# Loading the first input rows ahead of the weights in a decoder layer

### Which function is being tuned?

```python
x = x + mixer(layernorm(x))

def mixer(x, ...):
    proj = einsum('blh,ph->blp', x, in_proj_w)          # 512 -> 2 x 1024
    h_in, gate = split(proj, 2)
    hc = causal_conv(h_in.T, conv_w, 4 taps)
    u = silu(hc + conv_b)
    ts, Bm, Cm = split(einsum('bli,pi->blp', u, x_proj_w))
    dt = softplus(ts @ dt_proj_w.T + dt_proj_b)
    dA, dBx = exp(dt * -exp(A_log)), dt * u * Bm
    h = scan(dA, dBx)                                    # along the 128 steps
    y = (einsum(h, Cm) + D * u) * silu(gate)
    return y @ out_proj_w.T
```

### What does the change do?

SyncE issues the identity (which TensorE's transposes need), x of group 0 and two pieces of the projection weight first, then the two convolution weights with a semaphore of their own, then the other 21 weights. The setup work on ScalarE, TensorE and VectorE, with its wait for the weights, moves from the start of each program to the place in the first iteration ahead of the first use of such a weight.

```diff
@@ -140,7 +140,7 @@
         ps = stack.enter_context(nc.psum_tensor("ps", [P, 8, 512], F32))
 
 
-        w_loaded = sem("w_loaded")
+        w_loaded, ident_in, conv_in = sem("w_loaded"), sem("ident_in"), sem("conv_in")
         x_in, xres_in, x_out, enc_in = sem("x_in"), sem("xres_in"), sem("x_out"), sem("enc_in")
         win_in = [sem(f"win_in_{k}") for k in range(2)]
         const_done, setup_done, a_exp = sem("const_done"), sem("setup_done"), sem("a_exp")
@@ -173,11 +173,11 @@
         U0 = RING
         NSMALL = 6 + 2 * GB
 
-        resident = [(conv_w, conv_w_d), (conv_b, conv_b_d), (w_xt, w_xt_d),
+        resident = [(w_xt, w_xt_d),
                     (w_xbc, w_xbc_d), (w_dt, w_dt_d), (dt_b, dt_b_d), (a_neg, a_log_d), (d_skip, d_skip_d),
                     (w_outp, w_outp_d), (w_qk, w_qk_d), (b_qk, b_qk_d), (w_v, w_v_d), (b_v, b_v_d),
                     (w_o, w_o_d), (w_ct, w_ct_d), (b_ct, b_ct_d), (w_router, w_router_d),
-                    (w_down, w_down_d), (w_up, w_up_d), (ident, ident_d), (ident_bf, ident_bf_d), (ident4, ident4_d),
+                    (w_down, w_down_d), (w_up, w_up_d), (ident_bf, ident_bf_d), (ident4, ident4_d),
                     (band, band_d), (iota, iota_d)]
         ALL_W = 16 * len(resident)
 
@@ -239,9 +239,6 @@
 
         @block.sync
         def _(sp):
-            for dst, src in resident:
-                sp.dma_start(dst[:], src).then_inc(w_loaded, 16)
-
             def rows(dram, g):
                 return dram[bass.ds(g * GB, GB)].rearrange("b t h -> t b h")
 
@@ -265,9 +262,18 @@
                     reached(sp, ln_aggr["e"], i)
                 sp.dma_start(L.enc, ctx_d[i]).then_inc(L.enc_in, 16)
 
+            sp.dma_start(ident[:], ident_d).then_inc(ident_in, 16)
+            sp.dma_start(x_new[:], rows(x_d, 0)).then_inc(x_in, 16)
+            piece(1, 0)
+            piece(0, 1)
+            for dst, src in ((conv_w, conv_w_d), (conv_b, conv_b_d)):
+                sp.dma_start(dst[:], src).then_inc(conv_in, 16)
+            for dst, src in resident:
+                sp.dma_start(dst[:], src).then_inc(w_loaded, 16)
+
             def iteration(g, cur, nxt, p1, p2):
                 j = g + 1
-                if nxt:
+                if nxt and cur:
                     reached(sp, xt_ps["a"], j * 2)
                     sp.dma_start(x_new[:], rows(x_d, j)).then_inc(x_in, 16)
                     reached(sp, gin_ps, j * NQ - 1)
@@ -530,14 +536,18 @@
         @block.scalar
         def _(act):
 
-            act.wait_ge(w_loaded, ALL_W)
-            nc.scalar.activation(a_neg[:], a_neg[:], ACT.Exp).then_inc(a_exp, 1)
-            act.wait_ge(bo_ps, 1)
-            nc.scalar.copy(w_o[0:32, 0, :], ps[0:32, 0, 0:P]).then_inc(bo_done, 1)
-            act.wait_ge(bo_done, 1)
-            act.wait_ge(setup_done, 2)
-            act.wait_ge(da_zeroed, 1)
             act.wait_ge(const_done, 4)
+
+            def weights():
+                act.wait_ge(w_loaded, ALL_W)
+                nc.scalar.activation(a_neg[:], a_neg[:], ACT.Exp).then_inc(a_exp, 1)
+                act.wait_ge(bo_ps, 1)
+                nc.scalar.copy(w_o[0:32, 0, :], ps[0:32, 0, 0:P]).then_inc(bo_done, 1)
+                act.wait_ge(bo_done, 1)
+
+            def weights_made():
+                act.wait_ge(setup_done, 2)
+                act.wait_ge(da_zeroed, 1)
 
             def bank_free(g, kind, n):
 
@@ -1036,6 +1046,7 @@
                 x_norm(j, 1)
                 x_copy(j, 0)
                 x_copy(j, 1)
+                act.wait_ge(conv_in, 32)
                 tap3(j, 0)
                 tap3(j, 1)
                 gate_raw(j, 0)
@@ -1046,11 +1057,13 @@
                 u_silu(j, 1)
                 u_silu(j, 2)
                 u_silu(j, 3)
+                weights()
                 ts_copy(j)
                 gate_silu(j, 0)
                 step_size(j, 0)
                 step_size(j, 1)
                 bc_rows(j)
+                weights_made()
                 soft_exp(j, 0)
                 soft_one(j, 0)
                 soft_ln(j, 0)
@@ -1134,12 +1147,16 @@
 
         @block.tensor
         def _(pe):
-            pe.wait_ge(w_loaded, ALL_W)
-
-            nc.tensor.matmul(ps[0:32, 0, 0:P], b_v[:, 0, :], w_o[:, 0, :], start=True, stop=False)
-            nc.tensor.matmul(ps[0:32, 0, 0:P], b_v[:, 1, :], w_o[:, 1, :], start=False, stop=True).then_inc(bo_ps, 1)
-            pe.wait_ge(bo_done, 1)
+            pe.wait_ge(ident_in, 16)
             pe.wait_ge(att_zero, 3)
+
+            def weights():
+                pe.wait_ge(w_loaded, ALL_W)
+                nc.tensor.matmul(ps[0:32, 0, 0:P], b_v[:, 0, :], w_o[:, 0, :], start=True, stop=False)
+                nc.tensor.matmul(ps[0:32, 0, 0:P], b_v[:, 1, :], w_o[:, 1, :], start=False, stop=True).then_inc(bo_ps, 1)
+
+            def weights_made():
+                pe.wait_ge(bo_done, 1)
 
             def transposed_x(g, k, cur, p1):
 
@@ -1724,16 +1743,17 @@
 
         @block.vector
         def _(dve):
-            dve.wait_ge(a_exp, 1)
             dve.wait_ge(const_done, 4)
-            nc.vector.tensor_scalar(a_neg[:], a_neg[:], -1.0, None, ALU.mult).then_inc(setup_done, 1)
-
-            nc.vector.tensor_scalar(b_qk[:, 0:NJ], b_qk[:, 0:NJ], 0.25, None, ALU.mult).then_inc(setup_done, 1)
-            dve.wait_ge(bo_done, 1)
-            nc.vector.memset(ps[:, 0:DAR, :].rearrange("p s (n t) -> p s n t", t=T)[:, :, :, 0:1], 0.0).then_inc(da_zeroed, 1)
             dve.sem_inc(h_done, H0)
             dve.sem_inc(hc_used, U0)
             dve.wait_ge(att_zero, 3)
+
+            def weights():
+                dve.wait_ge(a_exp, 1)
+                nc.vector.tensor_scalar(a_neg[:], a_neg[:], -1.0, None, ALU.mult).then_inc(setup_done, 1)
+                nc.vector.tensor_scalar(b_qk[:, 0:NJ], b_qk[:, 0:NJ], 0.25, None, ALU.mult).then_inc(setup_done, 1)
+                dve.wait_ge(bo_done, 1)
+                nc.vector.memset(ps[:, 0:DAR, :].rearrange("p s (n t) -> p s n t", t=T)[:, :, :, 0:1], 0.0).then_inc(da_zeroed, 1)
 
             def hold():
 
```

### Where does the old version spend its time?

The page is one execution under the profiler, slowest core; times in us unless marked ns, Lnnn a source line. Parts: engine busy times, 40 slices in busy tenths (PEclk is TensorE's granted clock), DMA queues, the critical chain, the costliest instruction groups (busy, mean ns, idle before and its releaser), DMA issues.

```text
span 4884.2 us, 142078 instructions
## 1 busy us (share of the span) xinstructions
PE 4537.1 (93%) x52548; PEld 3339.0 (68%) x52548; DVE 4252.6 (87%) x5795; ACT 4281.4 (88%) x9026; POOL 4505.7 (92%) x3726
## 2 busy tenths in 40 slices
PE   5799999999999999999999999999999999999977
PEld 4576767776767776767767676777667777677754
DVE  3788989899988899988899988899989899888883
ACT  5788999988999988999988999988999989999873
POOL 3999999999999999999999999999999999999991
PEclk8899999999999999999999999999999999999999
DMA  3211222212222212222212222212222212222200
GB/s 127 80 55 64 77 80 79 84 49 73 77 79 80 84 47 75 77 79 79 84 40 82 77 79 80 84 38 84 77 80 79 84 35 88 77 79 80 71 8 19
DMA packets 119316, 350.46 MB, mean 72 GB/s; under 512 B 18688, under 2 KB 19456, under 8 KB 118528
## 3 DMA queue, kind: packets, MB, share of 16 engines
q1 hardware_dynamic: 118656, 341.51, 20.3%
HBM read 323.64 MB, written 17.83 MB: 70 GB/s over the span
## 4 chain that ended last, share of the span: by engine, by line
PE 41%; POOL 34%; issue 12%; DVE 8%; DMA 2%; ACT 1%; POOLq 0%; SPq 0%; DVEq 0%; ACTq 0%
POOL ring L351 21%; POOL ring L360 12%; PE ps L1321 8%; PE ps L1371 7%; PE ps L1394 6%; DVE ring L1789 3%; PE ps L1351 3%; DMA bc<-bc_rows 2%; PE ps L1210 2%; PE ps L1276 2%; PE ps L1265 2%; PE ps L1237 2%; DVE nmax L1813 2%; PE ps L1301 2%; DVE hc L1895 1%
## 5 line engine op out<-in xcount | busy, mean ns | idle before, releaser
L351 POOL TENSOR_TENSOR ring<-du,bc 128x512 f32<-128x512 f32 x2048 | 2581.9, 1288 | 205.1 <-PE ps L1321 109.4
L360 POOL TENSOR_TENSOR ring<-ring,bc 128x512 f32<-128x512 f32 x1536 | 1947.2, 1290 | 48.3 <-DVE ring L1789 42.4
L1789 DVE TENSOR_TENSOR_SCAN ring<-ps,ring 128x512 f32<-128x512 f32 x1536 | 1828.8, 1211 | 184.3 <-ACT ps L564 154.3
L564 ACT ACTIVATE ps<-delta,a_neg 128x254 f32<-128x254 f32 x4096 | 1760.7, 469 | 159.2 <-DVE ring L1789 150.4
L1321 PE MATMUL ps<-ident,ring 128*128 128x128 f32 x8192 | 1073.8, 277 | 54.2 <-POOL ring L360 51.7
L1321 PEld LDWEIGHTS ps<-ident,ring 128*128 128x128 f32 x8192 | 914.8, 142 | 208.2 <-issue 140.4
L1789 DVE TENSOR_TENSOR_SCAN ps<-ps,ring 128x512 f32<-128x512 f32 x512 | 622.7, 1216 | 70.7 <-ACT ps L564 47.8
L1371 PE MATMUL ps<-xt_a,w_in 128*128 128x256 f32 x2048 | 477.0, 386 | 16.6 <-ACT yz L658 14.8
L1394 PE MATMUL ps<-w_in,xt_a 128*128 128x256 f32 x2048 | 472.6, 384 | 4.2 <-ACT delta L617 3.0
L726 ACT ACTIVATE probs_mem<-ps 128x768 f32<-128x768 f32 x504 | 443.1, 912 | 30.4 <-PE ps L1265 21.4
L1351 PE MATMUL ps<-w_outp,yz 128*128 128x512 f32 x1024 | 465.8, 593 | 2.7 <-issue 1.5
(11 more groups left out here) (174 smaller groups left out, 6280.7 us busy)
## 6 DMA issues: line engine op xcount, KB each, us to landing
w_in<-in_w_in SPq DMA_DIRECT2D x256, 512.0 KB, 3.6
bc<-bc_rows SPq DMA_DIRECT2D x256, 512.0 KB, 5.9
x_new<-in_x SPq DMA_DIRECT2D x32, 512.0 KB, 8.1
x_res<-in_x SPq DMA_DIRECT2D x32, 512.0 KB, 7.6
out<-x_att SPq DMA_DIRECT2D x32, 512.0 KB, 2.9
enc<-in_ctx SPq DMA_DIRECT2D x63, 256.0 KB, 3.4
w_outp<-in_w_outp SPq DMA_DIRECT2D x1, 2048.0 KB, 7.9
bc_rows<-bc_sb SPq DMA_DIRECT2D x128, 8.0 KB, 1.4
```

Of the source, the lines that this page charges most:

```text
L351: nc.gpsimd.tensor_tensor(ring[:, s % RING, :].rearrange("p (n t) -> p n t", n=2), du[:, q % 2, (ic % 2) * NT:(ic % 2 + 1) * NT].rearrange ...
L360: nc.gpsimd.tensor_tensor(ring[:, s % RING, :], ring[:, s % RING, :], bc[:, s % RS, 2:4, :].rearrange("p a t -> p (a t)"), ALU.mult).then_ ...
L564: nc.scalar.activation(ps[:, bank("step", s), (n % 2) * NT:(n % 2 + 1) * NT].rearrange("p (b t) -> p b t", b=GB)[:, :, 1:T], delta[:, ic, ...
L1789: nc.vector.tensor_tensor_scan(state, ps[:, bank("step", s), :], ring[:, s % RING, :], 0.0, ALU.mult, ALU.add).then_inc(h_done, 1)
```

### How long did it take before?

| | |
|---|---|
| median of 3 runs | 4900.89 us (4900.83 to 4907.75) |
| the profiled execution's own time | 4886.05 us |
| its span in the profile | 4884.2 us |
| TensorE matmul busy | 4537.1 us, 93% |
| VectorE busy | 4252.6 us, 87% |
| ScalarE busy | 4281.4 us, 88% |
| GpSimd busy | 4505.7 us, 92% |
| all engines' busy time up to 17.0 us | 1.28 us ScalarE, 1.82 us GpSimd, none on TensorE and VectorE |

### What was expected?

The prediction took the kernel as one long dependent pipeline, every engine 87 to 93 per cent busy, where an opening delay shifts everything. 13.8 - 1.0 = 12.8 us; 4900.9 - 12.8 = 4888.1 us; predicted 4888 us, range 4881 to 4895.

### Faster or slower?

Run time stayed within half a per cent, down by 0.23%.

| | before | after |
|---|---|---|
| median of 10 runs each | 4900.18 us (4888.72 to 4909.26) | 4888.50 us (4878.01 to 4893.79) |
| profiled execution, its span | 4884.2 us | 4878.9 us |
| granted TensorE clock over the span | 0.989 | 0.986 |

The ratio of after to before is 0.9977, with a 95% interval of 0.9967 to 0.9988: 5.9 to 16.2 us faster, 11.7 us by the medians.

The account below looks back on a forecast made before the run.

Parts of the forecast that it names:

- the offset reaches the end whole: Whole kernel: the opening's gain should reach the end, since later work waits only for earlier work of the same pipeline.
- The prediction's way to the other side: Loop: engines fall into another interleaving, each of 32 groups loses 0.8 us, 26 us in all, ending at 4914; slower: 0.03.
- The 13.8 us of the start: Opening: first sum over x starts at about 5.0 us and not at 18.84, 13.8 us earlier.
- The landing of x: Opening: x, second in the queue, issued at about 1.2 us, lands 3.6 us later, at about 4.8 us.
- The 1.0 us for the reload: Before the gate's Silu: a second table load of 1.28 us, only 0.27 us idle behind it, loses 1.0 us.
- the forecast's 12.8: Whole gain: 13.8 us from the earlier first sum less 1.0 us lost on the chain to the first step size.

Follow-up runs that it names:

- both table loads out of the way: Kernel after, with a copy of four zeros before ScalarE's wait for x, and Exp moved ahead of the third h projection: 4875.91 us, ratio 0.9963 to before.

### Why was the prediction right, and the term that was missing?

**What decided it.** The change makes the kernel 11.7 us faster because work on the first rows of x starts 12.26 us earlier, at 6.58 us and not at 18.84. Nothing overlaps in the first iteration, so the first scan follows 11.07 us earlier. Both halves of the change, the early transfer of x and the later waits for the weights, are needed. With x loaded early but the engines still waiting for all weights, the kernel took 1.0005 times the time of before (0.9996 to 1.0014), and its first scan came 4.49 us later. With the waits moved but x still behind the weights it took 1.0002 times (0.9993 to 1.0011), and its first scan came 0.45 us later.

**That the offset reaches the end whole.** The prediction said so since every later step waits only for earlier steps of the same pipeline. The runs bear it out as far as they can tell: with 36.33 us of copies put ahead of the first sum, the first scan came 23.8 us later than in the kernel before, and the kernel took 25.8 us more, with an interval of 17.1 to 30.8. In the two traces all 32 iterations ran 24.0 to 27.0 us apart. The prediction's way to the other side, a loop that falls into another interleaving and loses 0.8 us in each iteration, did not come: after 14 iterations the distance was 12.20 us, where it had been 11.61 after one. A single pair of profiles could have misled here. In the two profiled executions, before and after the change, only 5.3 us of difference are left at the end. Between the second and the 29th load of x_res, one of which stands in each of the 32 iterations, the changed kernel's execution lost 12.8 us, 12.1 of them in seven iterations in which TensorE's granted clock was 0.98 or 0.99; in the execution of before it was 1.00 in all 27. In the worst of the seven the clock was 0.67 on average over 10 us, and the iteration took 3.1 us longer. Nothing ties this to the change: both kernels show mean clocks of 0.983 to 0.987 over 10 and 23 runs, and the profiled execution of before was an unusually good one (0.989, and 4886 us where the median is 4900). Medians over ten runs are what shows the gain.

**The 13.8 us of the start.** This is the step that failed. The forecast had the first sum at 5.0 us; it started at 6.58, 12.26 us earlier and not 13.8. The landing of x was read to within half a microsecond: 4.8 us by the nearest row of the profile, and 5.3 measured. Missing was a load of ScalarE's function tables, 1.28 us, between that landing and the sum. It had been in the timeline before, at 0.75 us, hidden under the transfers, and the forecast took ScalarE's wait for the weights as its first work and did not ask where the load would go. With a dummy copy of four elements ahead of the wait for x, the load ran at 0.75 us again and the first sum started at 5.04 us.

**The 1.0 us for the reload.** The mechanism was right, the size a little high. The Exp moved between two Silus brought two more table loads. The first one fitted into ScalarE's wait for ts, which the step sizes are computed from; the second stood ahead of the gate's Silu. The forecast let only the 0.27 us that ScalarE was idle ahead of the first step size take up a part of it. From the copy of ts to the first scan it took 15.99 us, and 15.30 before: 0.69 us. The Silu itself lost 1.42 us. The first step size regained 0.36 of them, and the steps up to and with the next copy, of bc_sb, another 0.37: there 0.22 us of idle time went, and the four step sizes took 1.55 us and not 1.70. With the Exp moved into ScalarE's wait for the third part of the projection, it took 15.29 us. The load itself is 1.28 us in every row here. The Trainium skill, "ScalarE: Activation LUTs", section "What ACT_TABLE_LOAD costs", gives about 1283 ns for it, which agrees, and adds about 1380 ns of drain for each switch. No such drain shows here: the load starts 0.02 us after the copy of ts ends, and the Silu 0.02 us after its load ends.

**A third term that was not in the sum.** Between the first sum and the copy of ts the gain shrinks from 12.26 to 11.76 us. Half of it, 0.25 us, is in the first two parts of the projection: their 32 matmuls took 9.90 us after and 9.65 before. The starts of these matmuls show where it lies. In every trace they come 0.43 us apart at first and 0.22 us apart later, at twice the pace, and what differs is how many are far apart. Gaps of over 0.3 us number 12 before and 13 after. With the waits moved but x behind the weights there are 7, in 8.60 us; with the copies ahead of the first sum 9, in 9.06; with both table loads out of the way 14, in 10.12; with x early but the wait for all weights at the start 14, in 10.05. In this last kernel no transfer ran beside the matmuls that are 0.43 us apart, so it is not the transfers. What ends this stretch was not isolated. The other 0.25 us are spread over the later steps up to the copy of ts.

**The sum.** 12.26 - 0.50 - 0.69 = 11.07 us at the first scan stand against the forecast's 12.8. The medians moved by 11.7 us, with an interval of 5.9 to 16.2, too wide to tell the two apart. That the forecast time of 4888 us came within 0.5 us of the measured one is luck: its sum was 1.7 us too high, and the median of before moved by 0.7 us with seven more runs.

### What carries over to other kernels?

Loading first what is used first gains nothing as long as a wait for everything stands ahead of its first use, and moving the wait gains nothing as long as the data comes last; look for both. In a dependent pipeline like this one a microsecond of the opening is about a microsecond of the kernel, so follow each hidden piece of setup of the opening (table loads too) to where it will stand once its shade is gone. A gain of 0.2% is read from the starts of the same steps in two traces, and confirmed by medians; the spans of one pair of profiles can be off by more than half of it.

### What was not expected of the hardware and the program?

- In all six traces a table load stands ahead of ScalarE's first function, even where that is only an Identity or a copy, and how early it runs went with the number of waits ahead of the function; why was not isolated. With one wait (the kernel before, and the one with the dummy copy) the load ran at 0.75 us. With two or three (the kernel after, and those with the new order of transfers alone, with the moved waits alone and with the copies ahead of the first sum) it stood behind one of them and started at 4.99 to 20.82 us, as the wait allowed. The Trainium skill, "ScalarE: Activation LUTs", section "Table sets: the hidden batching unit", says that cheap functions are in every set. The traces agree for later switches: the copies here draw no load. The first load is there all the same.
- TensorE's granted clock fell to 0.67 over 10 us in the middle of the loop, after 10 us of which it was busy 9.27, and cost this iteration about 3 us. Such dips, at other places in each execution, go with the spread of 20 us among the 23 runs of one kernel on one chip.
- The first matmuls of the projection come at half the pace, though the profile's granted clock is 1.00 there: in the kernel before, 13 of the 32 begin in the 5.35 us up to 34.0 us, and 19 in the 4.3 us behind that. The first ones start 0.43 us apart and the others 0.22, so the granted clock does not tell of this stretch.
